# Summing the scan states by accumulating transposes, and turning the sum back

**Trace summary.** The page is one execution under the profiler, slowest core; times in us unless marked ns, Lnnn a source line. Parts: engine busy times, 40 slices in busy tenths (PEclk is TensorE's granted clock), DMA queues, the critical chain, the costliest instruction groups (busy, mean ns, idle before and its releaser), DMA issues.

```text
span 195.2 us, 3265 instructions; the slowest of 8 cores (193.6 to 195.2 us)
## 1 busy us (share of the span) xinstructions
PE 186.0 (95%) x1177; PEld 167.5 (86%) x1177; DVE 106.7 (55%) x201; ACT 114.0 (58%) x333; POOL 115.7 (59%) x89
## 2 busy tenths in 40 slices
PE   5989887999999999999998999999999999999994
PEld 5978686999996687788678899999999999988893
DVE  4367299999999799583130242414141423264452
ACT  2356489997998598520057448555756565554230
POOL 5004024999999999740007785976787676538200
PEclk9999999988888888888888888888888888888888
DMA  3999699999999970000029900092919330000001
GB/s 74 283 287 352 218 162 285 296 346 317 363 332 305 356 302 8 0 0 2 3 60 314 312 18 3 18 369 69 361 52 376 109 158 0 0 0 3 0 0 54
DMA packets 6477, 32.06 MB, mean 164 GB/s; under 512 B 861, under 2 KB 1533, under 8 KB 3902
## 3 DMA queue, kind: packets, MB, share of 16 engines
q1 hardware_dynamic: 6462, 31.87, 50.1%
HBM read 31.58 MB, written 0.28 MB: 163 GB/s over the span
## 4 chain that ended last, share of the span: by engine, by line
PE 82%; DMA 6%; DVE 3%; SPq 3%; ACT 3%; issue 1%; POOL 1%; DVEq 0%
PE bank L1058 20%; PE bank L1199 17%; DMA w_big<-in_w_gate 6%; PE bank L1050 5%; PE bank L1051 5%; PE bank L1052 5%; PE bank L1243 5%; PE bank L1216 4%; PE bank L1176 4%; PE bank L1088 4%; PE bank L1252 2%; SPq L278 1%; PE bank L1038 1%; PE bank L1192 1%; ACT pr L633 1%
## 5 line engine op out<-in xcount | busy, mean ns | idle before, releaser
L435 POOL TENSOR_TENSOR w_big_lo<-w_big,wd_hi 128x2048 fp32r<-128x2048 f32 (+1 forms) x9 | 36.8, 4084 | 22.4 <-ACT wd_hi L641 22.4
L1199 PEld LDWEIGHTS bank<-ch,ident 128*128 128x128 f32 x256 | 36.9, 223 | 6.1 <-issue 6.1
L569 ACT ACTIVATE bank<-dt,na 128x127 f32<-128x127 f32 x128 | 39.1, 354 | 0.0
L1199 PE MATMUL bank<-ch,ident 128*128 128x128 f32 x256 | 37.8, 308 | 0.0
L1058 PEld LDWEIGHTS bank<-xt,wq_sb 128*128 128x128 f32 x256 | 35.6, 223 | 1.1 <-issue 0.6
L1058 PE MATMUL bank<-xt,wq_sb 128*128 128x128 f32 x256 | 35.7, 307 | 0.0
L411 POOL TENSOR_TENSOR dbu<-dtu,bbc 128x1024 f32<-128x1024 f32 x14 | 32.8, 2356 | 0.6 <-ACT bbc L581 0.5
L836 DVE TENSOR_TENSOR_SCAN bank<-bank,dbu 128x512 f32<-128x512 f32 x25 | 30.1, 1218 | 1.3 <-ACT bank L569 1.3
L633 ACT ACTIVATE pr<-sm,nmx 128x128 f32<-128x128 f32 x32 | 12.5, 392 | 19.6 <-DVE nmx L916 19.6
L926 DVE TENSOR_TENSOR pt_lo<-bank,pt_hi 128x512 fp32r<-128x512 f32 (+1 forms) x9 | 5.7, 631 | 21.2 <-ACT pt_hi L653 21.2
L851 DVE TENSOR_TENSOR ch<-bank,cbc 128x512 f32<-128x512 f32 x25 | 16.7, 673 | 0.0
(11 more groups left out here) (162 smaller groups left out, 343.1 us busy)
## 6 DMA issues: line engine op xcount, KB each, us to landing
w_big<-in_w_d SPq DMA_DIRECT2D x8, 1024.0 KB, 10.7
wq_sb<-in_w_q SPq DMA_DIRECT2D x8, 1024.0 KB, 13.1
w_big<-in_w_x_in SPq DMA_DIRECT2D x4, 512.0 KB, 8.9
w_big<-in_w_gate SPq DMA_DIRECT2D x4, 512.0 KB, 13.1
w_kv<-in_w_k SPq DMA_DIRECT2D x4, 512.0 KB, 9.9
wo_sb<-in_w_out SPq DMA_DIRECT2D x1, 2048.0 KB, 16.5
w_kv<-in_w_v SPq DMA_DIRECT2D x1, 2048.0 KB, 21.2
w_kv<-in_w_a SPq DMA_DIRECT2D x1, 1024.0 KB, 6.2
```

Of the source, the lines that this page charges most:

```text
L435: nc.gpsimd.tensor_tensor(wd_lo[:, s, heads], wd_sb[:, s, heads], wd_hi[:, g % WD_HI_SLOTS, heads].bitcast(F32), ALU.subtract).then_inc(wd ...
L569: last = act(bank[q % 4][:, SEQ * n + 1:SEQ * (n + 1)], dt[:, c, 1:], ACT.Exp, scale=na[:, c, PART * j + n:PART * j + n + 1])
L1199: ins = mm(to, ident[:, :], ch[:, q % CH_SLOTS, SEQ * n:SEQ * (n + 1)], start=False, stop=q % PARTS == PARTS - 1 and n == PART - 1)
```

**Old kernel.**

- time, median of 3 runs: 175.69 us (175.19 to 176.16)
- span of the profiled execution, slowest core: 195.2 us
- spans of all cores: 193.6 to 195.2 us
- mean granted TensorE clock, by core: 0.842 to 0.849 of full speed
- granted clock from 40 us to the end: 0.81
- PE busy: 186.0 us (95% of the span)
- DVE / ACT / POOL busy: 55% / 58% / 59%
- share of the chain that ended last: PE 82%
- state sums (L1199), PE: 256 instructions, 37.8 us

**Computes.**

```python
proj = hidden_states @ W_in.T
x, gate = (proj[..., :D_IN], proj[..., D_IN:])
...
def step(state, inp):
    dt_t, B_t, C_t, u_t = inp
    dA = jnp.exp(dt_t[..., None] * A)
    state = state * dA + (dt_t * u_t)[..., None] * B_t[:, None, :]
    y = jnp.einsum('bdn,bn->bd', state, C_t)
    return (state, y)
...
y = ys.transpose(1, 0, 2) + x * D
y = y * jax.nn.silu(gate)
return y @ W_out.T
```

**Modification.** For seven of the eight chunks (`TURNED`) the sums are made by accumulating transposes: the states are the operand that is loaded, the identity is streamed, and the sum lies in PSUM with tokens on the partitions. ScalarE copies it to `yt` in SBUF, TensorE turns it back into the other columns of the same bank, and `gated` reads it there. The last chunk is summed as before. The places of the gated products, of the output projections and of one gate product on GpSimd are moved.

```diff
+TURNED = NC - 1
+BACK_AFTER = tuple(PARTS * c + 5 for c in range(TURNED))
-OUT_AFTER = (14, 15, 21, 22, 24, 26)
+OUT_AFTER = (15, 16, 19, 22, 26, 29)
-GATED_AFTER = (9, 13, 18, 21, 25, 28, 31)
+GATED_AFTER = (8, 12, 16, 20, 24, 28, 31)
+SUMS_COPIED = tuple(PARTS * c + 7 for c in range(TURNED))
-SILU_AFTER = (5, 8, 11, 14)
+SILU_AFTER = (4, 8, 11, 14)
...
+            yt = sb("yt", [P, 2, SEQ], sc)
...
+            def sums_copy(c):
+
+                eng.wait_ge(ch_free, PARTS * (c + 1))
+                if c >= 2:
+                    eng.wait_ge(yb_full, c - 1)
+                act(yt[:, c % 2, :], y_bank[c % 2][:, 0:SEQ], ACT.Copy).then_inc(yt_ok, 1)
...
+                if q in SUMS_COPIED:
+                    sums_copy(SUMS_COPIED.index(q))
...
-                eng.wait_ge(ch_free, PARTS * (c + 1))
+                if c < TURNED:
+                    eng.wait_ge(yb_full, c + 1)
+                else:
+                    eng.wait_ge(ch_free, STEPS)
...
-                nc.vector.tensor_tensor(y[:, c % Y_SLOTS, :], y_bank[c % 2][:, 0:SEQ], sg[:, c, :], ALU.mult).then_inc(y_ok, 1)
+                sums = y_bank[c % 2][:, SEQ:2 * SEQ] if c < TURNED else y_bank[c % 2][:, 0:SEQ]
+                nc.vector.tensor_tensor(y[:, c % Y_SLOTS, :], sums, sg[:, c, :], ALU.mult).then_inc(y_ok, 1)
...
-                mm(to, ident[:, :], ud[:, c, :], start=True, stop=False)
+
+                def add(states, start, stop):
+
+                    if c < TURNED:
+                        return mm(to, states, ident[:, :], start=start, stop=stop, is_transpose=True)
+                    return mm(to, ident[:, :], states, start=start, stop=stop)
+
+                add(ud[:, c, :], True, False)
                 for q in range(PARTS * c, PARTS * (c + 1)):
+                    if q == STEPS - 1:
+                        out_part(NC - 2)
...
-                        ins = mm(to, ident[:, :], ch[:, q % CH_SLOTS, SEQ * n:SEQ * (n + 1)], start=False,
-                                 stop=q % PARTS == PARTS - 1 and n == PART - 1)
+                        ins = add(ch[:, q % CH_SLOTS, SEQ * n:SEQ * (n + 1)], False,
+                                  q % PARTS == PARTS - 1 and n == PART - 1)
                     ins.then_inc(ch_free, 1)
+                    if q in BACK_AFTER:
+                        turn_back(BACK_AFTER.index(q))
...
+            def turn_back(c):
+
+                eng.wait_ge(yt_ok, c + 1)
+                nc.tensor.transpose(y_bank[c % 2][:, SEQ:2 * SEQ], yt[:, c % 2, :], ident[:, :]).then_inc(yb_full, 1)
...
             for c in range(NC):
                 state_sums(c)
-            out_part(NC - 2)
             out_part(NC - 1)
```

More of the change, by code:

```diff
@@ L211, in bass_decoder @@
         bc_out, c_in = sem("bc_out"), sems("c_in", PARTS)
+        yt_ok, yb_full = sem("yt_ok"), sem("yb_full")
         dtu_ok, da_full, dbu0_ok, dbu_full, scan_ok, ch_full, ch_free, y_ok, o_full, y_free = (
```

**After the run.** The kernel now needs 1.0% more time.

| | before | after |
|---|---|---|
| time, median | 175.87 us (4 runs, 175.19 to 176.16) | 177.84 us (4 runs, 177.44 to 177.93) |
| ratio, 95% interval | | 1.0104 (1.0066 to 1.0143) |
| span of the profiled execution, slowest core | 195.2 us | 175.7 us |
| mean granted TensorE clock of the cores | 0.842 to 0.849 | 0.99 to 1.00 |
| PE busy | 186.0 us | 155.2 us |

A forecast was written before the change was run, and what follows sets the result against it. The prediction took TensorE to bound the state-space stage, with VectorE the next limit: stage end at 88.6 instead of 97.0 us, 8.4 us gained, less 1.7 us for clock and small waits, gives 169.0 us, range 165.8 to 174.5.

The forecast's parts named there:

- the state-space stage is bound by TensorE: From 37 to 97 us TensorE never pauses and VectorE waits for its sums; the change saves net 15 us of TensorE's work.
- the 97.0 us as the end of the stage before: End of the state-space stage read from the old trace; the forecast moves it to 88.6 us.
- the 8.4 us that the sum took off: Stage end at 88.6 instead of 97.0 us, giving 167.3 us at the old clock.
- The price of a transpose: In the state sums: an addition takes two instructions, 0.27 us; a transpose of the same size one, 0.13 us.
- The end that VectorE allows: At the stage's end: VectorE's last product with C ends near 86 us without its waits for TensorE; what follows reaches 88.6.
- I expect no new wait that lasts: ScalarE's seven copies, about 0.3 us each, fit its idle time; copy and turn back fall two parts ahead of the gated product.
- The way to the other side: Transposes and idle time drop TensorE's clock to 1.2 GHz for most of the stage: 184 us; chance of slower 0.12.
- The price named for it: TensorE's remaining 45 us of work would take over 70 us at the low clock, ending the stage some 8 us later.
- 1.7 us of the forecast: Taken off the 8.4 us gain for TensorE's clock and small waits of a chunk's longer way.

**Why the prediction was wrong.**

**The main cause.** 169.0 us was forecast, a gain of 6.7 us; the kernel took 177.84 us against 175.87. At the clock of the timed executions, 0.99 and more, TensorE did not set the end of the state-space stage in the kernel before; VectorE did. Profiled at that clock, the kernel before had, on its slowest core, TensorE busy for 40.0 and VectorE for 40.0 of the 40 us from 40 to 80 us, and no scan or product of VectorE waited for TensorE. GpSimd was busy for 39.6 us of it, but nothing of VectorE waited for it either. The change took 8.2 us of TensorE's busy time out of that stretch, and the stage, from VectorE's first scan to the residual, became 1.6 us longer, 61.1 instead of 59.5 us, by waits at its end. With half of the additions simply left out of the kernel before, about 13.7 us less work (64 additions of two instructions, 0.107 us each), the stage was only 0.8 us shorter, 58.7 us, on the four cores whose clock held.

**The step that failed** is the premise of the sum, that "the state-space stage is bound by TensorE", and with it the 97.0 us as the end of the stage before. It was read from an execution with a granted clock of 0.81. There it held: an addition took 0.27 us, TensorE never paused, VectorE waited 2.85 and 2.38 us, and the stage ended at 97.0 us. At the clock of the timed executions an addition takes 0.22 us (8 instructions in 0.89 us), the two waits don't exist, and the stage ended at 85.8 to 88.2 us. So the kernel before ended its stage no later than the 88.6 us that were forecast for the kernel after; of the 8.4 us that the sum took off, nothing was there to be had. The Trainium skill, "TensorE: Matmul & The Clock Gate", Part 1, describes a peak-current limiter that holds the whole die at 13/16 of the clock; the level agrees with the 0.81 here, and the whole die doesn't: in one execution two cores of a die had 0.84 and the other two 0.99.

The warning stood in the numbers: a span of 195.2 us beside a time of 175.69 us. The 19.5 us were taken for the profiler's cost; the profiled execution of the kernel after spans 1.7 us less than its time. The old trace had the answer as well, as an estimate: 60 us of TensorE's work at 0.81 is 48.6 us at full clock, which from 37 us ends at 86 us, about where VectorE's own work ends. The two engines were level, and relieving one of them could give little.

**The price of a transpose** (half of an addition) was right: one instruction instead of two, 0.11 against 0.22 us at full clock, 0.13 against 0.27 at 0.81.

**The end that VectorE allows**, 86 us for its last product and 88.6 us for the residual, was right within 1.1 us: 85.8 and 89.7 us on the slowest core, 84.1 and 88.0 us on the first one. In part that is luck. The product's end at 91.87 us less the waits of 2.85 and 2.38 us is 86.6 us and not 86, which would have put the residual at 89.3 us; and in that trace a scan had waited another 1.27 us for ScalarE at 68 us, which was not taken off. The forecast named this bound and then subtracted it from the wrong end of before.

**"I expect no new wait that lasts"** was wrong, and this makes the kernel slower and not only equal. Three waits came up, all in the last ten of the 32 parts:

- The gated product of chunk 6 stands ahead of VectorE's last two products with C and waits for its sum to be turned back, 0.9 us on cores whose scans ran freely. The turn back stands behind the sum of part 29, whose product GpSimd ends only at 81.3 us on such a core (54.4 us behind the first scan, as in the kernel before, where no turn back stands behind it). With the gated product moved behind the last two, that wait is gone.
- The output projection of chunk 6 stands ahead of the last part's sums, 0.86 us on TensorE. In the kernel before it filled the time in which TensorE waited for the last gated product. Put back alone, it gave 0.6 us of the stage on six cores.
- On some cores ScalarE stands in front of a copy, 2.46 us in one case, and the decays behind it come late for a scan, 0.2 to 1.0 us. With the copies one part later that wait is gone on all cores.

Read from the trace, the first two are up to 1.5 of the 1.6 us; the third is what the other cores had on top. Measured by taking them out, they are less. With all three taken out and the transposes kept, the stage took 60.0 to 60.1 us, so 1.0 to 1.1 us of the 1.6 came back, 0.6 of it by the projection. The other 0.5 us remained: the last gated product still waited 2.01 us instead of 1.55. Its likely cause, an older projection and the turn back between the sums of parts 29 and 30, was read from the order of the instructions and not tested. That kernel took 179.05 us against 179.26 us of the kernel before on the same chip, ratio 0.9999 (0.9965 to 1.0032): no gain, with some 12 us less work for TensorE (an estimate: 119 additions at 0.107 us less, seven turns back at 0.107 us more). That the loss is gone can't be read from this time, as the unchanged kernel after had executions of 179.30 and 179.32 us there.

**The way to the other side** that I named, a clock at 1.2 GHz for most of the stage, didn't come. The granted clock was 1.00 in most of the stretches of 4 us from 42 to 90 us, in spite of additions that were nearly all transposes; it was 0.59 in the stretch from 74 to 78 us on the slowest core, and on three cores of eight it didn't dip at all. The price named for it didn't follow from its terms either: 45 us of work at 0.23 instead of 0.13 us an instruction are 80 us, which from 37 us would end 20 us later than 97 us, not 8. The Trainium skill, "TensorE: Matmul & The Clock Gate", Part 4, says that the clock doesn't count transposes as busy in the same way. These runs neither show nor refute it: the dips came behind pauses of TensorE (2.38 us on each of the five cores), and the kernel with half of its additions left out, none of them transposes, fell to 0.50 too, behind pauses of 0.4 to 1.0 us.

**Where the forecast gain is.** With cores at a clock near 0.84 the kernel without the three waits took 189.85 us against 196.43 us for the kernel before, 6.6 us less. The forecast of 6.7 us had been read from an execution at that clock. That the two figures are so close is partly luck: 1.7 us of the forecast was a guess, and the kernel after itself was not timed at that clock. In the comparison that counts, at 0.99, the gain doesn't exist.

**What to carry to other kernels.**

Compare the span of a profiled execution with the time it is to explain, and look at the granted clock, before any row is priced: when the clock differs, one engine's durations are scaled and the bound can be another engine. An engine that is busy all the time is not yet the bound; ask whether the others wait for it, and how far the next one is behind, because the gain ends there. When a path is made longer to save work on an engine, look at the last pieces of the stage, where nothing is left to cover the longer way, and at in-order engines that have to wait in front of the new instruction with urgent work behind it.

**What the runs showed of the hardware.**

TensorE's clock can differ between the cores of one die: in one execution four cores of a die had 0.835 to 0.837, while the other die had two at 0.99 and two at 0.84. The same program took 187.3 and 174.1 us on the two kinds.

The clock fell to the 1.2 GHz level during the stage behind short pauses, and not always. In one execution of the kernel after, TensorE waited 2.38 to 2.39 us for the same product of GpSimd on all eight cores. On five of them the granted clock then fell to 0.50, on core 3 from 74 to 77 us; on three it stayed at 1.00. On core 3 the projection behind the wait took 1.92 us instead of 1.02. In the kernel with the three waits taken out, core 0 waited 2.39 us at 73.35 us, and the same projection took 1.02 us:

```profile
73.35 0.66 PE L1215 MATMUL bank<-ident,ch 128*128 128x128 f32 x4 [2.39 <-POOL ch L395]
73.84 1.02 PE L1249 MATMUL bank<-wo_sb,y 128*128 128x512 f32 x2
```

So a change that gives an engine pauses can give a part of its saving back by the clock, and on some cores only.
